# Attention kernel with two score streams: TensorE's order of work laid out over two steps, with every second product in one block

### Which function is being tuned?

```python
xn = _layernorm(x)
# branch 1: q, k, v = xn @ Wq, xn @ Wk, xn @ Wv ; 16 query heads on 8 key heads
scores = jnp.einsum('bsnd,btnd->bnst', q4, k4) * scale        # per batch and head 1024 x 1024
probs = jax.nn.softmax(scores, axis=-1)
a_dot = jnp.einsum('bnst,btnd->bsnd', probs, v4)
# branch 2: q, k, v = _svd_moe(xn, ...), weights chosen per batch by a top-2 gate
attn = jax.nn.softmax(jnp.einsum('bhsd,bhtd->bhst', q, k), axis=-1)
ctx = jnp.einsum('bhst,bhtd->bhsd', attn, v)
out = x + (a_dot * (1 - w) + a_mem * w) + _svd_moe(ctx, oWm, ...)
```

### Which lines change?

The product of an odd step is done in two halves and that of an even step in one block. TensorE's order now repeats every two steps. In an even step: scores 0, maxima group 0, scores 1 and 2, first half of the product of the step before, maxima group 1, scores 3. In an odd step: scores 0, second half of that product, maxima group 0, scores 1, maxima group 1, scores 2 and 3, and the whole product of the even step before. So an odd step's product is finished one step later than it was, and a unit's last product after scores 0 of step 1 of the next unit. The turned maxima move from step 4 (after two scores) to step 5 (after one); turned heads and tasks stay in steps 3 and 7, between scores 1 and maxima group 1.

```diff
--- before.py
+++ after.py
@@ -276,7 +276,7 @@
                 score_ring.append(("score", J * s + j))
                 if j == 1 and kt == K_HEADS and turns_heads(u):
                     score_ring.append(("heads", u))
-                if j == 1 and kt == K_TURN and turns_maxima(u):
+                if j == 0 and kt == K_TURN + 1 and turns_maxima(u):
                     score_ring.append(("turn", u))
                 if j == 1 and kt == K_ACT and placed(A_ROW, u):
                     score_ring.append(("task", u))
@@ -807,9 +807,7 @@
 
 
                 u, t = q // T, q % T
-                if t == 0 and side == 0:
-                    return
-                cols = slice(side * (HQ // 2), (side + 1) * (HQ // 2)) if t else slice(0, HQ)
+                cols = slice(side * (HQ // 2), (side + 1) * (HQ // 2)) if t % 2 else slice(0, HQ)
                 pe.wait_ge(exp_done, J * (q + 1))
                 if t == 0:
                     if u >= 1:
@@ -820,7 +818,7 @@
                     last = nc.tensor.matmul(pv_bank[32 * j:32 * j + 32, cols], v_now[:, (u // 2) % 2, t, j, :],
                                             p_exp[:, q % 2, j, cols], start=(t == 0),
                                             stop=(t == T - 1 and side == 1))
-                if side == 1:
+                if side == 1 or t % 2 == 0:
                     last.then_inc(pv_done, 1)
 
             def turn(u, dst):
@@ -865,30 +863,45 @@
                 if s == K_TURN - T:
                     taken("memory", 1, 0)
                     turn(-1, bank(0))
-                if has_scores(s):
-                    scores(s, 0)
-                    scores(s, 1)
-                if has_max(s):
-                    maxima(s, 0)
-                if has_scores(s):
-                    if kt == K_HEADS and turns_heads(u):
-                        score_bank_free("heads", u)
-                        turn_heads(u, score_bank("heads", u))
-                    if kt == K_TURN and turns_maxima(u):
+                if kt % 2 == 0:
+                    if has_scores(s):
+                        scores(s, 0)
+                    if has_max(s):
+                        maxima(s, 0)
+                    if has_scores(s):
+                        scores(s, 1)
+                        scores(s, 2)
+                    if has_pv(s):
+                        pv(s - 1, 0)
+                    if has_max(s):
+                        maxima(s, 1)
+                    if has_scores(s):
+                        scores(s, 3)
+                else:
+                    if has_scores(s):
+                        scores(s, 0)
+                    if has_pv(s - 1):
+                        pv(s - 2, 1)
+                    if kt == K_TURN + 1 and has_scores(s) and turns_maxima(u):
                         score_bank_free("turn", u)
                         turn(u, score_bank("turn", u))
-                    if kt == K_ACT and placed(A_ROW, u):
-                        score_bank_free("task", u)
-                        prepare(*placed(A_ROW, u), score_bank("task", u))
-                if has_pv(s):
-                    pv(s - 1, 0)
-                if has_scores(s):
-                    scores(s, 2)
-                    scores(s, 3)
-                if has_max(s):
-                    maxima(s, 1)
-                if has_pv(s):
-                    pv(s - 1, 1)
+                    if has_max(s):
+                        maxima(s, 0)
+                    if has_scores(s):
+                        scores(s, 1)
+                        if kt == K_HEADS and turns_heads(u):
+                            score_bank_free("heads", u)
+                            turn_heads(u, score_bank("heads", u))
+                        if kt == K_ACT and placed(A_ROW, u):
+                            score_bank_free("task", u)
+                            prepare(*placed(A_ROW, u), score_bank("task", u))
+                    if has_max(s):
+                        maxima(s, 1)
+                    if has_scores(s):
+                        scores(s, 2)
+                        scores(s, 3)
+                    if has_pv(s):
+                        pv(s - 1, 0)
                 if kt == K_DVE and placed(D_ROW, u):
                     slot_free("task", u)
                     name, part, r = placed(D_ROW, u)
@@ -899,6 +912,7 @@
                     else:
                         prepare(name, part, r, dst)
 
+            pv(LAST - 1, 1)
             pe.wait_ge(exp_done, LAST * J)
             turn_heads(NU, bank(2))
             for h in range(2):
```

### Where does the old version spend its time?

The page is one execution under the profiler, slowest core; times in us unless marked ns, Lnnn a source line. Parts: engine busy times, 40 slices in busy tenths (PEclk is TensorE's granted clock), DMA queues, the critical chain, the costliest instruction groups (busy, mean ns, idle before and its releaser), DMA issues.

```text
span 1425.3 us, 31801 instructions
## 1 busy us (share of the span) xinstructions
PE 1339.1 (94%) x12544; PEld 386.9 (27%) x12544; DVE 1268.6 (89%) x1334; ACT 1202.0 (84%) x2347; POOL 248.4 (17%) x428
## 2 busy tenths in 40 slices
PE   3589999999999999999999999999999999999997
PEld 1222222322222322223222232223222232222222
DVE  5889999989999999999899989898999989999980
ACT  3069988888999888898999988788898989999997
POOL 3150021303301003300331101130330100000001
PEclk8589999999999999999999999999999999999999
DMA  5332322311322231322331232231232223222200
GB/s 154 72 79 46 57 57 57 79 41 40 95 54 45 56 72 54 70 52 41 79 79 39 43 71 52 62 78 35 47 81 64 49 57 72 56 42 47 50 2 16
DMA packets 61880, 83.49 MB, mean 59 GB/s; under 512 B 15012, under 2 KB 32932, under 8 KB 61732
## 3 DMA queue, kind: packets, MB, share of 16 engines
q1 hardware_dynamic: 56256, 67.68, 23.3%
q0 software_dynamic: 3792, 12.59, 3.2%
q10 hardware_dynamic: 1684, 1.20, 0.3%
HBM read 66.21 MB, written 14.68 MB: 57 GB/s over the span
## 4 chain that ended last, share of the span: by engine, by line
PE 82%; DVE 9%; ACT 3%; issue 3%; POOL 2%; DMA 1%; ACTq 0%; SPq 0%; DVEq 0%; POOLq 0%
PE psum L820 36%; PE psum L802 23%; PE psum L787 14%; DVE neg_max L1093 6%; ACT p_exp L637 3%; PE psum L836 3%; PE psum L699 2%; PE psum L704 1%; PE psum L829 1%; PE psum L729 1%; DVE ug L1032 0%; PE psum L749 0%; DMA max_k<-k_parts 0%; DMA bias<-in_b_qkv 0%; ACTq L535 0%
## 5 line engine op out<-in xcount | busy, mean ns | idle before, releaser
L1093 DVE TENSOR_REDUCE neg_max<-psum 128x1 f32<-128x1024 f32 x1024 | 1189.6, 1214 | 94.5 <-PE psum L787 92.8
L637 ACT ACTIVATE p_exp<-psum 128x512 f32<-128x512 f32 x2048 | 1101.5, 597 | 141.2 <-PE psum L802 101.9
L820 PE MATMUL psum<-p_exp,v_now 128*32 128x256 f32 (+1 forms) x7680 | 645.6, 408 | 1.6 <-ACT p_exp L637 0.6
L802 PE MATMUL psum<-exp_q,exp_k 50*128 50x512 bf16 x2048 | 451.1, 388 | 19.1 <-ACT p_exp L637 18.3
L787 PE MATMUL psum<-max_k,max_q 48*128 48x512 bf16 x2048 | 428.4, 386 | 31.2 <-DVE neg_max L1093 22.6
L820 PEld LDWEIGHTS psum<-p_exp,v_now 128*32 128x32 f32 x7680 | 152.4, 108 | 368.6 <-ACT p_exp L637 248.9
L802 PEld LDWEIGHTS psum<-exp_q,exp_k 50*128 50x128 bf16 x2048 | 116.5, 93 | 489.7 <-ACT p_exp L637 385.8
L787 PEld LDWEIGHTS psum<-max_k,max_q 48*128 48x128 bf16 x2048 | 104.2, 95 | 56.3 <-DVE neg_max L1093 43.9
L492 POOL TENSOR_TENSOR ctx_all<-heads_sb,sum_inv 128x128 f32<-128x128 f32 x64 | 26.0, 407 | 469.8 <-DVE sum_inv L1100 469.7
L481 POOL CAST top<-neg_max 128x16 bf16<-128x16 f32 x64 | 12.6, 197 | 524.4 <-DVE neg_max L1093 524.4
L836 PE MATMUL psum<-ident,pv_sb 128*128 128x128 f32 x256 | 42.0, 286 | 0.9 <-ACT pv_sb L609 0.8
(11 more groups left out here) (103 smaller groups left out, 413.0 us busy)
## 6 DMA issues: line engine op xcount, KB each, us to landing
max_q<-q_parts SPq DMA_DIRECT2D x64, 192.0 KB
max_q<-q_parts SPq DMA_DIRECT2D x64, 128.0 KB
exp_q<-shift SPq DMA_DIRECT2D x512, 1.0 KB
max_k<-k_parts SPq DMA_DIRECT2D x64, 96.0 KB
exp_q<-q_parts SPq DMA_DIRECT2D x64, 96.0 KB
exp_k<-k_parts SPq DMA_DIRECT2D x64, 96.0 KB
max_q<-q_parts SPq DMA_DIRECT2D x64, 64.0 KB
max_k<-k_parts SPq DMA_DIRECT2D x64, 64.0 KB
```

What stands on the lines that cost most here:

```text
L637: nc.scalar.activation(p_exp[:, s % 2, j, :], score_bank("score", J * s + j), ACT.Exp, scale=SCALE).then_inc(exp_done, 1)
L802: nc.tensor.matmul(score_bank("score", n), exp_k[at:at + KX, g % 2, p, kt * 128:(kt + 1) * 128], exp_q[at:at + KX, g % 2, p, half * HQ:(ha ...
L820: last = nc.tensor.matmul(pv_bank[32 * j:32 * j + 32, cols], v_now[:, (u // 2) % 2, t, j, :], p_exp[:, q % 2, j, cols], start=(t == 0), st ...
L1093: nc.vector.tensor_reduce(neg_max[:, mu % 2, col:col + 1], max_slot("max", n), AX.X, ALU.max, negate=True).then_inc(ring_free, 1)
```

### What were the times without the change?

| | |
|---|---|
| median of 3 runs | 1434.15 us (1427.7 to 1434.48) |
| profiled execution: own time, span | 1427.13 us, 1425.3 us |
| mean granted TensorE clock | 0.976 of full speed |
| TensorE (PE) busy | 1339.1 us, 94% |
| VectorE (DVE) busy | 1268.6 us, 89% |
| ScalarE (ACT) busy | 1202.0 us, 84% |
| GpSimd (POOL) busy | 248.4 us, 17% |

### What was expected?

The prediction took TensorE to bound the main loop, VectorE and ScalarE close behind. Blocks (-46 us) and lone matmuls (+56) gave about +10, less some 5 hidden, plus 3 for bursts: +8 on 1434.15, so 1442 us, range 1400 to 1466.

### Did it help?

The edit hardly moved the run time (+0.47%).

The changed kernel takes 1436.22 us, the median of 20 runs (1432.56 to 1439.39). The kernel before, run beside it 20 times, takes 1427.92 us (1424.75 to 1434.48). The medians differ by 8.3 us (0.58%); the ratio on record is 1.0047, with a 95% interval of 1.0035 to 1.0059: slower by about 7 us. The 1434.15 us that the prediction started from was the median of only three of those runs.

The account below looks back on a forecast made before the run.

Parts of the forecast that it names:

- within 0.5%: Outcome class of the forecast: time within 0.5% of the kernel before, chance 0.22; faster had 0.35, slower 0.43.
- -46 for blocks: Products of steps 2, 4 and 6 of each unit, as blocks, save 0.24 us each, 192 in all: 46 us.
- +56 for lone matmuls: Odd-length stretches leave a short matmul without a partner; two steps need nine slots, not eight: 256 x 0.22 = 56 us more.
- -5 hidden: In step 0, part of the extra slot hides in the wait for the emptied bank: some 5 us less.
- +3 for bursts: Scores come in bursts of three or four against three banks; waits for exponentials and maxima add 3 us.
- TensorE sets the pace: In the main loop, 82% of the chain of waits lies on TensorE, with VectorE and ScalarE close behind.
- the 0.15 and the 0.09: Savings per block on TensorE: 0.15 us as a block beats two halves, 0.09 us for a switch to a product.
- The strongest other way: Lone matmuls fall into TensorE's waits, the 46 us come off in good part, ending near 1405 us; faster had chance 0.35.

### Why was the prediction right in direction and wrong in its terms?

**The main cause of the outcome.** The change turns (transposes) a unit's maxima one step later. ScalarE makes the softmax shift from them, and eight small DMA copies take it to where the next unit's scores read it. These copies now go out later in the unit. In three units their tail meets the three stores with which GpSimd writes out the query parts for the next batch element. TensorE stands still for about 2.8 us at the start of the next unit, and behind two of the three waits it runs at half clock (the granted clock 0.50, that is 1.2 of 2.4 GHz) for 3.4 to 6.8 us. With GpSimd's split of the query parts, and so the stores, moved behind the copies, and nothing else changed, the kernel took 1424.34 us instead of 1436.22, a ratio of 0.9966 (0.9951 to 0.9981) to the kernel before; the same move in the kernel before gave 1.0007 (0.9988 to 1.0027). Without this collision the change would be faster by 0.3%, with it it is slower by 0.5%. The prediction had no term for it: it never asked by when the turned maxima are needed, though the diff moves them.

By the Trainium skill, "DMA: Bandwidth & Descriptors", section "Queues, rings and completion order", each DMA engine goes round between the queues that have work for it, a packet at a time. The trace agrees as far as it goes: the copies stand in the hardware queue and the stores in the software queue, packets of both run between 353.84 and 358.21 us, and the copies land late when the DMA engines are 0.88 busy.

**The forecast of 8 us more, 1442 us.** The direction was right, and so, by luck, was the size of the step: 0.55% over 1434.15 was forecast, and the measured ratio is 1.0047 (by the medians, 0.58% over 1427.92). By the ratio this falls into "within 0.5%", the outcome that was given the least chance (0.22). The +8 was added up from -46 for blocks, +56 for lone matmuls, -5 hidden and +3 for bursts. The measured outcome is about 12 us of collision, which is in none of these, less about 4 us for all the rest. The level of 1442 was 6 us too high. Nearly all of that is the start of the sum: 1434.15 was the median of three runs that lay between 1427.7 and 1434.48, and the lowest of them was close to the median of twenty. Against 1427.92, the forecast time stands for a loss of 14 us, well above the measured 7 to 8. A starting time from three runs with such a spread should have been taken as uncertain by some 6 us.

**192 blocks take 0.24 us each off, 46 us.** TensorE sets the pace, the prediction said, so what its slots save comes off the time. This step failed. The kernel with the same blocks in the new order, every stretch of short matmuls even, the turned maxima in their old step and no wait for the copies had neither lone matmuls nor the collision, and yet took 1434.18 us, 6 us more than the kernel before instead of some 46 less. TensorE's busy time was only 9.0 us shorter (1330.1 against 1339.1), and the waits of the maxima's matmuls had grown from 31.2 to 44.1 us and those of ScalarE for scores from 101.9 to 160.2 us. Two other readings of the blocks do not hold either. Of the 0.24, 0.15 was read as the price of two halves over a block. With the new order kept and the products left in halves, two halves back to back took 1.00 us and a block 0.99, and the kernel took 1437.50 us, 1 us from the changed one. The fixed part is paid for each stretch of products between short matmuls, about 0.24 us (the 0.15 and the 0.09 at its start); the changed kernel has three such stretches in two steps, and the kernel before four. The page "TensorEngine Tiling (Array Packing)" of the Trainium skill, section "Key Properties", says that a change of tiling mode, and not just of tile, drains TensorE; the traces agree that a change of mode costs time, but do not show that it is a drain. Nor is fewer changes the same as less time: with blocks alone, in the old order, the kernel took 1466.52 us, 38 us more than before. The scores then came four in a row against three banks, and ScalarE ran dry for 0.60 us in each two steps, behind the block.

**A lone matmul costs a slot of 0.22 us, 256 of them, 56 us.** Real, but not worth that. With every stretch made even, the kernel took 15.5 us less than its twin with the lone ones (1434.18 against 1449.73, both with the turned maxima back in step 4). TensorE's busy time fell by 24.5 us, and more waits for the two other engines took part of it back. In a quiet unit the change costs 0.1 us, as the prediction's account has it, but it arrives there differently: two quiet steps take 4.70 us instead of 4.48, with a wait for VectorE in the middle, though by the prediction's prices of TensorE's slots they should take no longer than before (4.38 us against 4.40). As the unit grows by 0.1 us only, the steps with extra work must give most of that back; why was not tested.

**Bursts cost 3 us.** No run measures this term alone. The waits that it stands for have grown in quiet steps: two of them take 4.70 us with 4.38 us of slots in the changed kernel, and 4.48 us with 4.40 in the kernel before, so 0.32 us of waits against 0.08. What bursts can do is seen with blocks alone in the old order, 38 us slower. The new order spreads the scores around the half products, and with it the same blocks come, without the collision, to 4 us less than the kernel before. A sum over TensorE's slots cannot see either number.

**The strongest other way, 1405 us if lone matmuls hide in waits.** It did not come: no kernel of this study had a median under 1424 us. VectorE alone needs 4.59 us for the maxima of two steps, above the 4.48 us in which the kernel before makes two quiet steps with VectorE busy throughout, so the quiet steps had nothing to give. Sixteen maxima are 18.4 us of a quiet unit's 19.4; by that estimate at most 1 us a unit was left to win, in the steps with extra work.

**What the prediction missed on the other side.** In three units with small gate steps on VectorE the changed kernel is 9.4 us faster in sum. There the maxima's matmuls of the kernel before wait 0.97, 1.48 and 0.50 us for VectorE within some 5 us (unit 6), and then the clock is at half speed for 3.4 us; in the changed kernel such waits at the same work are 0.63 and 0.16 us, and its clock stays up. Such units were short too with blocks alone in the old order (22.4 us) and with the new order and products in halves (21.9), so either part seems enough. Why was not tested.

**The later turned maxima are a trade.** Back in step 4 of the new order, they cost 0.4 us in every quiet unit, and the kernel took 1449.73 us, though the waits on the copies vanished. Alone in the old order, the later place cost 15 us (1444.34), as TensorE then waited for the copies in quiet units as well, 22 times and 15.9 us in all. Why step 4 is so dear in the new order stays open.

### What carries over to other kernels?

When a change moves a producer to a later step, follow its result to the consumer and list what else uses the same path in between; a margin that is ample in most rounds may be gone in the few with background traffic. Where three engines are each 84 to 94% busy, a sum over the slots of one of them says little: look at how evenly each feeds the next, against the number of buffers between them. Lay the lengths of all rounds of both traces side by side first: here five rounds of 64 held more than the whole loss.

### What did the runs show of the hardware?

- The two half products of a step (eight matmuls) in a row took 1.00 us, one block of the same work 0.99 us; apart, with short matmuls between, each half took 0.57 us. The fixed cost lies in the change of the kind of matmul.
- Two of three standstills of TensorE of 2.8 to 2.9 us in the changed kernel were followed, within 2 us, by a clock at half speed for 6.8 and 3.4 us, in which a half product took 1.08 us instead of 0.64; so a wait cost up to twice its length (units 12 and 13: +5.4 us for a wait of 2.79). Behind the third, just as long (2.84 us), the clock stayed at full speed (1.00 from 1042 to 1046 us).
- Eight DMA copies of 1 KB took 4.90 us to issue and about 6 us until their data could be used, with the DMA engines nearly idle (0.03 busy); with three stores of 256 KB in flight it was 9.84 us (349.81 to 359.65).
